# Local attention of a four-block network: odd heads' stacks moved to rows 64 to 114, and the two kinds of score products issued in turn

## The chip, the cores and the metric

The program runs on one core of one Trainium2 chip. The metric is the device time of one execution in microseconds (us), the median over several runs.

## What is computed

Four blocks in a row, each added to the residual `x` (8 sequences of 256 tokens, 256 channels, fp32) after a layer norm: a latent attention, a mixture of experts, a block-local attention, and a feed-forward with quantised weights. The change is in the third, 16 heads of 16 channels:

```python
x = x + _layernorm(_L1_attn_ref(_layernorm(x), Wq, bq, Wk, bk, Wv, bv))

def _local_attention(q, k, v):                      # blocks of 128 queries, 256 keys around each
    scores = einsum('nhbqd,nhbkd->nhbqk', qb, kb) / sqrt(d)
    probs = softmax(where(valid, scores, NEG))
    return einsum('nhbqk,nhbkd->nhbqd', probs, vb)

# the 62 tokens of largest query norm, with the first and the last, see all 256 keys instead
ctx = _local_attention(q, k, v).at[bn, bh, idx].set(g_ctx)
```

## The kernel before

The blocks run one after another. The local attention has two parts. `windowed_projections` computes the queries and keys as a sum of a high and a low fp32r part, stores them turned (channels on rows) into `qk_scratch` in device memory, finds the open tokens on VectorE (DVE) and stores two rows per head for them into `open_scratch`. It also loads the stacks of sequence 0. `windowed_heads` then works through 8 sequences of 16 heads.

A **stack** holds what one score product contracts over. `q_stack` and `k_stack` (three of each, a ring over the sequences, `RING = 3`) have one row per contracted term: 3 x 16 channel rows (high, low, high against high, high, low), two rows that open or close the halves of the keys (`STACK = 3 * HD + 2`, 50 rows), and a 51st row with the negative maximum of each query. Heads lie side by side in the free dimension. `load_stacks` (L1215 is its DMA) fills 16 rows of 8 heads with one DMA, six DMAs for a q and a k half; `load_open` (L1222) fills the two opening rows; 14 DMAs a sequence (`LOADS = 14`), all issued by SyncE (SP).

The work is written out by hand in **steps** of two heads, 8 steps a sequence; each engine walks `for s in ALL` and does at step `s` what is due at its lag. On TensorE (PE), at each step:

- `scores` (L1525), lag 0: per head two products `ws_ps` of 50 rows, 128 weight columns and 256 moving columns, queries on the output rows, so that DVE can take each query's maximum over the keys (`wtop`, L1609, one reduction per head). There are two banks, so head h+2 waits for the reduction of head h.
- `turned_scores` (L1547), lag 11 (`LST`): per head two products `wst_ps` of 51 rows, the same scores with keys on the output rows and the maximum subtracted by the 51st row. ScalarE (ACT) exponentiates both heads of a step at once (L1590, `wprobs`).
- every second step, lag 12: 16 products `wo_ps` (L1568) of probabilities and values, each 32 columns of weights wide, four of them side by side in the output rows; lag 14: two transposes back (L1574), which DVE divides by the row sums (L1614, L1616).
- once per sequence `turn_top` (L1535) transposes the 16 heads' maxima, ACT negates them (`wlowest`), and SP writes them by one DMA (L1497) into the 51st row of `q_stack`; `turned_scores` of that sequence waits for it.

Around the change the order on PE is

```python
for u in range(2):
    if p:
        scores(p[0], 2 * p[1] + u)
    if q:
        turned_scores(*q, u)
```

SP issues the loads of sequences 1 and 2 first, then for each sequence n the DMA of its maxima and the load of sequence n+2, which waits until `st_done` shows that the last wst products of sequence n-1 are issued and done. Twice per sequence DVE also takes the moments of the residual (L271 to L277), ahead of the next step's reductions in its queue.

Of the kernel before, what the change touches and what calls it, by code (L numbers as in the profile page):

```python
# [5 lines left out]
F32 = mybir.dt.float32  # L6
F32R = mybir.dt.float32r
# [1198 lines left out]

HALF = HEADS1 // 2
STACK = 3 * HD + 2

def load_stacks(sp, m, stack, of, half, n, done):

    hs = slice(half * HALF, (half + 1) * HALF)
# [6 lines left out]
def load_open(sp, m, stack, half, n, done):  # L1220

    sp.dma_start(stack[3 * HD:STACK, half * HALF:(half + 1) * HALF, :].bitcast(F32),  # L1222
                 m.io["open_scratch"][ds(n * HEADS1 + half * HALF, HALF), :, :].rearrange("h k t -> k h t")).then_inc(done, 16)

def windowed_projections(nc, m, a):
# [4 lines left out]
    with ExitStack() as ctx:  # L1231
# [29 lines left out]
        @block.sync  # L1261
        def _(sp):
            sp.wait_ge(flags_ready, 1)
            sp.dma_start(a["stacks"][1][3 * HD:STACK + 1, :, :].bitcast(F32),
                         flags[:, :].bitcast(F32).rearrange("k (o t) -> k o t", o=1).to_broadcast([3, HEADS1, T])
                         ).then_inc(stacks_in, 16)
# [24 lines left out]
            sp.wait_ge(stacks_in, 16 * (1 + 12 + 2))  # L1291
            for of in range(2):
                sp.wait_ge(stored[of][1], 64)

# [129 lines left out]
def windowed_heads(nc, m, a):  # L1424
# [3 lines left out]
    SCALE = HD ** -0.5  # L1428
    JOBS = HEADS1 + 1
    RING = 3  # L1430
    LOADS = 14
    LST, LPV, LCOPY, LBACK, LNORM, LSUM = 11, 12, 13, 14, 15, 16
    with ExitStack() as ctx:
        def sb(name, shape, dt=F32):
            return ctx.enter_context(nc.sbuf_tensor(name, shape, dt))
# [5 lines left out]
        ks = [a["stacks"][1]] + [sb(f"k_stack{r}", [STACK + 1, HEADS1, T], F32R) for r in range(1, RING)]  # L1441
# [35 lines left out]
        @block.sync  # L1477
        def _(sp):
            for r in range(1, RING):
                sp.dma_start(ks[r][3 * HD:STACK + 1, :, :].bitcast(F32),  # L1480
                             flags[:, :].bitcast(F32).rearrange("k (o t) -> k o t", o=1).to_broadcast([3, HEADS1, T])
                             ).then_inc(flags_in, 16)
# [30 lines left out]

        @block.tensor
        def _(pe):
            def scores(n, h):
                r, job = n % RING, n * JOBS + h
# [6 lines left out]
                for t in range(2):  # L1524
                    mm = pe.matmul(s_ps[job % 2][:, t, :], qs[r][0:STACK, h, t * P:(t + 1) * P], ks[r][0:STACK, h, :],  # L1525
                                   start=True, stop=True)
                mm.then_inc(s_done, 1)

            def turn_top(n):
                job = n * JOBS + HEADS1  # L1530
# [7 lines left out]
            def turned_scores(n, j, u):  # L1538
                g, r, h = n * PAIRS + j, n % RING, 2 * j + u
                if h == 0:  # L1540
                    pe.wait_ge(lowest_in[n % 2], 16 * (n // 2 + 1))
                    if n == 0:
                        pe.wait_ge(flags_in, 32)
                if u == 0:
                    wait(pe, exp_ready, g - 1)
                for k in range(2):
                    mm = pe.matmul(st_ps[g % 2][:, u, k, :], ks[r][0:STACK + 1, h, k * P:(k + 1) * P], qs[r][0:STACK + 1, h, :],  # L1547
                                   start=True, stop=True)
                if u == 1:
                    mm.then_inc(st_done, 1)  # L1550

            for s in ALL:
# [25 lines left out]
        def _(act):  # L1578
            for s in ALL:
                if (n := last(s, 1)) is not None:  # L1580
                    act.wait_ge(top_turned, n + 1)
                    if n >= 2:
                        act.wait_ge(lowest_in[n % 2], 16 * (n // 2))
# [42 lines left out]
def windowed_attention(nc, m):  # L1626

    with ExitStack() as ctx:
        def sb(name, shape, dt=F32, ctx=ctx):
# [1 line left out]

        a = dict(
            v=sb("wv", [P, NT, HEADS1, 2 * HD]),
            stacks=(sb("q_stack0", [STACK + 1, HEADS1, T], F32R), sb("k_stack0", [STACK + 1, HEADS1, T], F32R)),
            flags=sb("kflag_rounded", [3, T], F32R),
        )
        with ExitStack() as inner:
# [276 lines left out]
```

## Time and profile before

| | us |
|---|---|
| median of 3 runs | 1371.15 (1369.77 to 1375.61) |
| the profiled execution's own time | 1368.39 |
| its span in the profile | 1367.0 |
| PE busy | 1183.6 (87%) |
| DVE busy | 985.6 (72%) |
| ACT busy | 758.3 (55%) |
| DMA, mean over the span | 33 GB/s |

The profile lists, for one execution, when each instruction ran on each engine and what released it. PE stands for matrix products, PEld for the loads of their weights, which overlap them. A row's `x16` merges neighbouring instructions of one kind, and its time is from the start of the first to the end of the last; "mean ns" of a group is the mean duration of one, and where many overlap the sum of durations is larger than the busy time. The granted clock of PE is given in parts of its full 2.4 GHz. `ws_ps<-k_stack,q_stack 50*128 50x256` reads: weights of 50 rows and 128 columns, moving data of 50 rows and 256 columns. SPq rows are the issues of DMAs, not their transfer.

### The profile page before, as it was taken

The numbers are of one execution on the slowest core, as the hardware profiler recorded it, in microseconds if no ns is written. First come the engines' busy times: TensorE is split into PE (matmuls) and PEld (weight loads), VectorE is DVE, ScalarE is ACT, GpSimd is POOL, SyncE is SP. The second block draws the span as 40 slices with busy tenths as digits, with TensorE's granted clock in tenths as the row PEclk, the third lists the DMA queues.
The fourth block names the chain that finished last, engine by engine and source line by source line (L and its number), as shares of the span: only waits on it lengthen the run. The fifth ranks groups of instructions, "written<-read, shape, count | busy, mean of one in ns | idle before, by whom it ended". The sixth has DMA issues, their size and how long they took to land. (4 is left out here: it accounts for less than half of the span.)

```text
span 1367.0 us, 24208 instructions
## 1 busy us (share of the span) xinstructions
PE 1183.6 (87%) x7424; PEld 1020.3 (75%) x7424; DVE 985.6 (72%) x2352; ACT 758.3 (55%) x1741; POOL 420.8 (31%) x437
## 2 busy tenths in 40 slices
PE   3479999999999648999999999998774899996795
PEld 2369999999999547888888888887663666663684
DVE  4799999999999776667766776775564455553465
ACT  5367777777777564665665665665510343344543
POOL 4577777777777540001000100100200011012023
PEclk9799999999999868999999999999795555557897
DMA  5000000000000234000000000000388254520201
GB/s 208 1 1 1 0 0 0 0 0 0 0 0 0 60 115 139 0 0 2 0 0 0 0 0 0 0 0 0 107 226 95 33 68 48 72 25 2 74 15 46
DMA packets 27791, 45.76 MB, mean 33 GB/s; under 512 B 3308, under 2 KB 21247, under 8 KB 27263
## 3 DMA queue, kind: packets, MB, share of 16 engines
q1 hardware_dynamic: 27743, 45.17, 14.9%
q8 instruction: 24, 0.39, 0.1%
q14 instruction: 24, 0.20, 0.0%
HBM read 34.14 MB, written 10.75 MB: 33 GB/s over the span
## 5 line engine op out<-in xcount | busy, mean ns | idle before, releaser
L289 POOL TENSOR_TENSOR r_rstd<-r_ve,minus_half 128x2 f32<-128x2 f32 x24 | 17.4, 725 | 660.5 <-DVE r_ve L277 660.5
L394 PE MATMUL h_ps<-xt,up_w 128*128 (+1 forms) x384 | 166.7, 434 | 2.2 <-DVE up_w L1068 2.2
L732 POOL TENSOR_TENSOR probs<-probs,inv 128x256 f32<-128x256 f32 (+1 forms) x128 | 125.8, 1002 | 100.4 <-DVE inv L760 100.4
L395 PE MATMUL h_ps<-xt,up_w 128*128 (+1 forms) x384 | 150.6, 392 | 0.0
L396 PE MATMUL h_ps<-xt,up_w 128*128 (+1 forms) x384 | 150.3, 392 | 0.0
L811 DVE TENSOR_TENSOR qpart<-qb,trig 64x512 f32<-64x512 f32 x128 | 136.0, 1063 | 7.2 <-ACT qb L678 4.3
L1590 ACT ACTIVATE wprobs<-wst_ps 128x1024 f32<-128x1024 f32 x64 | 65.5, 1025 | 112.6 <-PE wst_ps L1547 112.6
L1609 DVE TENSOR_REDUCE wtop<-ws_ps 128x2 f32<-128x512 f32 x128 | 86.4, 691 | 47.1 <-PE ws_ps L1525 47.1
L716 ACT ACTIVATE probs<-probs,neg 128x128 f32<-128x128 f32 (+1 forms) x256 | 113.9, 460 | 2.3 <-DVE neg L781 2.3
L1525 PE MATMUL ws_ps<-k_stack,q_stack 50*128 50x256 f32 x256 | 85.9, 442 | 29.9 <-PEq L1231 13.3
L394 PE MATMUL eo_ps<-down_w,h_parts 128*128 128x256 f32 x384 | 108.5, 282 | 1.1 <-DVE h_parts L1085 1.1
L395 PE MATMUL eo_ps<-down_w,h_parts 128*128 128x256 f32 x384 | 108.6, 283 | 0.0
L396 PE MATMUL eo_ps<-down_w,h_parts 128*128 128x256 f32 x384 | 108.3, 282 | 0.0
L1090 DVE TENSOR_TENSOR gated<-gated,h_ps 128x512 f32<-128x512 f32 x88 | 60.4, 686 | 62.5 <-ACT gated L1033 62.5
L1525 PEld LDWEIGHTS ws_ps<-k_stack,q_stack 50*128 50x128 f32 x256 | 65.0, 312 | 46.2 <-issue 22.2
L687 ACT CAST qr<-qsum 128x512 fp32r<-128x512 f32 x64 | 39.8, 621 | 106.6 <-DVE qsum L767 106.6
L1024 ACT CAST h_parts<-hid 128x512 fp32r<-128x512 f32 x96 | 59.6, 621 | 67.6 <-DVE hid L1080 60.8
L1085 DVE TENSOR_TENSOR h_parts<-hid,h_parts 128x512 fp32r<-128x512 f32 x96 | 66.5, 693 | 33.8 <-ACT h_parts L1024 33.8
L1033 ACT COPY gated<-h_ps 128x512 f32<-128x512 f32 x88 | 51.5, 585 | 69.9 <-PE h_ps L396 69.9
L748 POOL TENSOR_TENSOR qsum<-qb,trig 128x512 f32<-128x512 f32 x64 | 83.9, 1310 | 6.2 <-ACT qb L678 6.2
L394 PEld LDWEIGHTS h_ps<-xt,up_w 128*128 128x128 f32 x384 | 73.6, 192 | 16.0 <-DVE up_w L1068 2.4
L396 PEld LDWEIGHTS h_ps<-xt,up_w 128*128 128x128 f32 x384 | 72.5, 189 | 16.3
(210 smaller groups left out, 3800.8 us busy)
## 6 DMA issues: line engine op xcount, KB each, us to landing
experts_raw<-in_experts SPq DMA_DIRECT2D x12, 768.0 KB, 4.2
qk_scratch<-wqk SPq DMA_DIRECT2D x16, 512.0 KB, 4.0
q_stack<-qk_scratch SPq DMA_DIRECT2D x48, 128.0 KB
k_stack<-qk_scratch SPq DMA_DIRECT2D x48, 128.0 KB
codes<-in_codes SPq DMA_DIRECT2D x1, 2304.0 KB, 8.9
x_res<-in_x SPq DMA_DIRECT2D x4, 512.0 KB, 5.9
wd_raw<-in_wd SPq DMA_DIRECT2D x1, 2048.0 KB, 10.6
wp_raw<-in_wp SPq DMA_DIRECT2D x1, 2048.0 KB, 15.0
```

Source lines behind the costliest of these rows:

```text
L394: pe.matmul(out, sh, mh, start=start and k == 0, stop=False, skip_group_check=True)
L395: pe.matmul(out, sh, ml, start=False, stop=False, skip_group_check=True)
L396: mm = pe.matmul(out, sl, mh, start=False, stop=stop and k == n - 1, skip_group_check=True)
L716: ins = act.activation(probs[:, j % 4, u, cols], probs[:, j % 4, u, cols], ACT.Exp, bias=neg[:, j % 4, 2 * u + t:2 * u + t + 1], scale=SCA ...
L732: ins = pool.tensor_tensor(probs[:, j % 4, :, cols], probs[:, j % 4, :, cols], inv[:, j % 4, t:4:2].rearrange("p (u o) -> p u o", o=1).to_ ...
L748: pool.tensor_tensor(qsum[:, r, :].rearrange("p (u t) -> p u t", u=2), qb[:, r, :].rearrange("p (u t) -> p u t", u=2), cos, ALU.mult).then ...
L811: ins = dve.tensor_tensor(qpart[a:a + 64, :].rearrange("p (u t) -> p u t", u=2), qb[z:z + 64, r, :].rearrange("p (u t) -> p u t", u=2), w[ ...
L1085: dve.tensor_tensor(h[:, r, 1, :], hid[:, r, :], h[:, r, 0, :].bitcast(F32), ALU.subtract).then_inc(h_low, 1)
L1090: dve.tensor_tensor(gated[:, r, :], gated[:, r, :], h1_ps[r][:, :], ALU.mult).then_inc(product_ready, 1)
L1525: mm = pe.matmul(s_ps[job % 2][:, t, :], qs[r][0:STACK, h, t * P:(t + 1) * P], ks[r][0:STACK, h, :], start=True, stop=True)
L1590: act.activation(probs[:, g % 4].rearrange("p u k t -> p (u k t)"), st_ps[g % 2].rearrange("p u k t -> p (u k t)"), ACT.Exp, scale=SCALE). ...
L1609: dve.tensor_reduce(top[:, n % 2, :, h], s_ps[(n * JOBS + h) % 2][:, :, :], AX.X, ALU.max).then_inc(top_ready, 1)
```

## The change

The stacks become tiles of 128 rows with 8 heads side by side in place of 51 rows with 16: head 2j lies on rows 0 to 50, head 2j+1 on rows 64 to 114 (`ODD = 64`), both at free position j. Every DMA that fills a stack, its flags or its 51st row is split in two, one per half of the rows, each with half the heads. On PE the two products of `scores` and of `turned_scores` are no longer issued in pairs but one ws and one wst in turn, and the wst products belong to the other parity than the ws products beside them.

```diff
+ODD = P // 2
...
+    pairs = HALF // 2
+    hs = slice(half * pairs, (half + 1) * pairs)
     for j, part in enumerate(((0, 1, 0), (0, 0, 1))[of]):
-        sp.dma_start(stack[j * HD:(j + 1) * HD, hs, :].bitcast(F32),
-                     m.io["qk_scratch"][of, part, half, :, ds(n * T, T)].rearrange("(h d) t -> d h t", h=HALF)
+        heads = m.io["qk_scratch"][of, part, half, :, ds(n * T, T)].rearrange("(h u d) t -> u d h t", h=pairs, u=2)
+        for u in range(2):
+            sp.dma_start(stack[ODD * u + j * HD:ODD * u + (j + 1) * HD, hs, :].bitcast(F32), heads[u]).then_inc(done, 16)
...
-    LOADS = 14
+    LOADS = 28
...
-        qs = [a["stacks"][0]] + [sb(f"q_stack{r}", [STACK + 1, HEADS1, T], F32R) for r in range(1, RING)]
+        qs = [a["stacks"][0]] + [sb(f"q_stack{r}", [P, HALF, T], F32R) for r in range(1, RING)]
...
-                sp.dma_start(qs[n % RING][STACK:STACK + 1, :, :].bitcast(F32), lowest[:, n % 2, :].bitcast(F32)
-                             ).then_inc(lowest_in[n % 2], 16)
+                for u in range(2):
+                    at = u * ODD + STACK
+                    sp.dma_start(qs[n % RING][at:at + 1, :, :].bitcast(F32), lowest[u:HEADS1:2, n % 2, :].bitcast(F32)
+                                 ).then_inc(lowest_in[n % 2], 16)
...
+            def scores(n, h, t):
+                r, job, rows = n % RING, n * JOBS + h, slice(ODD * (h % 2), ODD * (h % 2) + STACK)
+                mm = pe.matmul(s_ps[job % 2][:, t, :], qs[r][rows, h // 2, t * P:(t + 1) * P], ks[r][rows, h // 2, :],
+                               start=True, stop=True)
...
+            def turned_scores(n, j, u, k):
+                g, r, rows = n * PAIRS + j, n % RING, slice(ODD * u, ODD * u + STACK + 1)
+                mm = pe.matmul(st_ps[g % 2][:, u, k, :], ks[r][rows, j, k * P:(k + 1) * P], qs[r][rows, j, :],
+                               start=True, stop=True)
+                if u == 0 and k == 1:
                     mm.then_inc(st_done, 1)
...
                 for u in range(2):
                     if p:
-                        scores(p[0], 2 * p[1] + u)
+                        scores_free(p[0], 2 * p[1] + u)
                     if q:
-                        turned_scores(*q, u)
+                        turned_free(*q, u == 0)
+                    for t in range(2):
+                        if p:
+                            scores(p[0], 2 * p[1] + u, t)
+                        if q:
+                            turned_scores(*q, 1 - u, t)
```

The waits that stood inside `scores` and `turned_scores` are now in `scores_free` and `turned_free`, both ahead of the four products that follow.

On PE, at a step of the middle of the stage just after the maxima of a sequence are turned, the products stood like this before (`ws_ps` and `wst_ps` are the two kinds of scores, the numbers their banks or the stack of the ring; the numbers behind a tile name count buffers):

```order
L1535 MATMUL ws_ps0<-ident,wtop 128x128 x2
L1525 MATMUL ws_ps1<-k_stack1,q_stack1 128x256 x2
L1547 MATMUL wst_ps1<-q_stack2,k_stack2 128x256 x2
L1525 MATMUL ws_ps0<-k_stack1,q_stack1 128x256 x2
L1547 MATMUL wst_ps1<-q_stack2,k_stack2 128x256 x2
```

and now at the same place:

```order
L1547 MATMUL ws_ps0<-ident,wtop 128x128 x2
L1536 MATMUL ws_ps1<-k_stack1,q_stack1 128x256
L1561 MATMUL wst_ps1<-q_stack2,k_stack2 128x256
L1536 MATMUL ws_ps1<-k_stack1,q_stack1 128x256
L1561 MATMUL wst_ps1<-q_stack2,k_stack2 128x256
L1536 MATMUL ws_ps0<-k_stack1,q_stack1 128x256
L1561 MATMUL wst_ps1<-q_stack2,k_stack2 128x256
```

The same products are issued, but every ws product now has a wst product of the other row half behind it, and the second ws of a head comes two places later than before.

On SP, at the start of the stage, the end of the load of sequence 2 and the DMAs of the maxima (`wlowest`) stood like this:

```order
L1222 DMA q_stack2<-open_scratch 2x8x256
L1215 DMA q_stack2<-qk_scratch 16x8x256 x3
L1215 DMA k_stack2<-qk_scratch 16x8x256 x3
L1222 DMA q_stack2<-open_scratch 2x8x256
L1497 DMA q_stack0<-wlowest 1x16x256
```

and now:

```order
L1227 DMA q_stack2<-open_scratch 2x4x256 x2
L1219 DMA q_stack2<-qk_scratch 16x4x256 x6
L1219 DMA k_stack2<-qk_scratch 16x4x256 x6
L1227 DMA q_stack2<-open_scratch 2x4x256 x2
L1506 DMA q_stack0<-wlowest 1x8x256 x2
```

The order of SP is the same, and each of its DMAs has become two with half the heads each.

## Rows read from the trace of the kernel before

**Rows 1.** Page, parts 1 and 2: busy time, and the clock in 40 slices.

```profile
PE 1183.6 (87%) x7424; PEld 1020.3 (75%) x7424; DVE 985.6 (72%) x2352; ACT 758.3 (55%) x1741; POOL 420.8 (31%) x437
...
PEclk9799999999999868999999999999795555557897
```

**Rows 2.** Busy time by stretch: length, engines (x instructions), clock, DMA share, GB/s.

```profile
1103.24:1128.41 25.17, 23.97 (x139) 16.67 (x138) 14.98 (x37) 10.60 (x15) 3.04 (x5) 0.57 0.54 65
1128.41:1154.97 26.56, 25.93 (x139) 18.05 (x138) 15.08 (x37) 10.60 (x15) 3.05 (x5) 0.50 0.52 62
```

**Rows 3.** Timeline of one section: start, us, engine, line, operation, [idle before].

```profile
1108.41 0.79 PE L1525 MATMUL ws_ps<-k_stack,q_stack 50*128 50x256 f32 x2
...
1109.24 0.69 DVE L1609 TENSOR_REDUCE wtop<-ws_ps 128x2 f32<-128x512 f32 x1 [0.19 <-PE ws_ps L1525]
1109.43 0.62 PE L1525 MATMUL ws_ps<-k_stack,q_stack 50*128 50x256 f32 x2
...
1111.57 0.62 PE L1547 MATMUL wst_ps<-q_stack,k_stack 51*128 51x256 f32 x2
...
1112.12 1.93 PE L1568 MATMUL wo_ps<-wprobs,wv 128*32 128x256 f32 x16
...
1114.61 0.79 PE L1525 MATMUL ws_ps<-k_stack,q_stack 50*128 50x256 f32 x2
```

**Rows 4.** Groups, 1028 to 1256 us: line, operation, xcount, busy, mean ns, idle.

```profile
L1609 DVE TENSOR_REDUCE wtop<-ws_ps 128x2 f32<-128x512 f32 x128 | 86.4, 691 | 47.1 <-PE ws_ps L1525 47.1
L1525 PE MATMUL ws_ps<-k_stack,q_stack 50*128 50x256 f32 x256 | 85.9, 442 | 29.9 <-PEq L1231 13.3 <-DMA q_stack<-open_scratch 9.2 <-DVE wtop L1609 7.3
...
L1590 ACT ACTIVATE wprobs<-wst_ps 128x1024 f32<-128x1024 f32 x64 | 65.5, 1025 | 112.6 <-PE wst_ps L1547 112.6
...
L1568 PE MATMUL wo_ps<-wprobs,wv 128*32 128x256 f32 x512 | 56.8, 588 | 3.8 <-ACT wprobs L1590 3.8
```

**Rows 5.** Timeline where ws products run alone, first sequence.

```profile
1033.91 1.29 DVE L1609 TENSOR_REDUCE wtop<-ws_ps 128x2 f32<-128x512 f32 x2 [0.28 <-PE ws_ps L1525]
...
1034.66 1.39 PE L1525 MATMUL ws_ps<-k_stack,q_stack 50*128 50x256 f32 x4 [0.18 <-DVE wtop L1609]
```

**Rows 6.** Timeline, DVE and PE, around the two statistics of a sequence.

```profile
1122.76 1.28 DVE L1609 TENSOR_REDUCE wtop<-ws_ps 128x2 f32<-128x512 f32 x2
...
1125.50 1.93 PE L1568 MATMUL wo_ps<-wprobs,wv 128*32 128x256 f32 x16
...
1129.75 1.28 DVE L1609 TENSOR_REDUCE wtop<-ws_ps 128x2 f32<-128x512 f32 x2
```

**Rows 7.** Busy time of three stretches, and SP's issues of stack loads.

```profile
989.00:996.00 7.00, 7.00 (x37) 6.09 (x35) 3.43 (x5) 3.08 (x5) 0.00 (x0) 1.00 0.80 301
1031.50:1062.80 31.30, 13.81 (x40) 9.69 (x40) 12.87 (x20) 1.66 (x2) 0.00 (x0) 0.50 0.92 106
1111.50:1125.00 13.50, 12.87 (x71) 8.93 (x70) 7.71 (x19) 5.74 (x10) 0.88 (x2) 0.50 1.01 120
...
1043.04 2.88 SPq L1215 DMA_DIRECT2D q_stack<-qk_scratch  x3
...
1110.52 1.25 SPq L1215 DMA_DIRECT2D q_stack<-qk_scratch  x3
```

**Rows 8.** Timeline: PE's first wst products and what they waited for.

```profile
1063.58 0.79 PE L1547 MATMUL wst_ps<-q_stack,k_stack 51*128 51x256 f32 x2 [6.52 <-DMA q_stack<-wlowest]
```

**Rows 9.** Stretches and timeline rows at the full clock.

```profile
1104.00:1107.00 3.00, 2.43 (x23) 1.89 (x25) 2.93 (x9) 1.60 (x3) 0.90 (x2) 1.00 0.03 8
...
1233.60:1250.60 17.00, 13.04 (x131) 8.11 (x130) 6.00 (x28) 12.39 (x18) 3.20 (x6) 1.00 0.01 2
...
1105.32 0.50 PE L1525 MATMUL ws_ps<-k_stack,q_stack 50*128 50x256 f32 x2 [0.57 <-DVE wtop L1609]
...
1238.80 1.07 PE L1568 MATMUL wo_ps<-wprobs,wv 128*32 128x256 f32 x16 [0.64 <-ACT wprobs L1590]
...
1240.17 1.01 PEld L1547 LDWEIGHTS wst_ps<-q_stack,k_stack 51*128 51x128 f32 x8 [0.17 <-ACT wprobs L1590]
```

More of the change, by code:

```diff
@@ L1208, with load_open @@
 STACK = 3 * HD + 2
+ODD = P // 2
 def load_stacks(sp, m, stack, of, half, n, done):
-    hs = slice(half * HALF, (half + 1) * HALF)
+    pairs = HALF // 2
+    hs = slice(half * pairs, (half + 1) * pairs)
     for j, part in enumerate(((0, 1, 0), (0, 0, 1))[of]):
-        sp.dma_start(stack[j * HD:(j + 1) * HD, hs, :].bitcast(F32),
-                     m.io["qk_scratch"][of, part, half, :, ds(n * T, T)].rearrange("(h d) t -> d h t", h=HALF)
+        heads = m.io["qk_scratch"][of, part, half, :, ds(n * T, T)].rearrange("(h u d) t -> u d h t", h=pairs, u=2)
+        for u in range(2):
+            sp.dma_start(stack[ODD * u + j * HD:ODD * u + (j + 1) * HD, hs, :].bitcast(F32), heads[u]).then_inc(done, 16)
+def load_open(sp, m, stack, half, n, done):
+    pairs = HALF // 2
+    heads = m.io["open_scratch"][ds(n * HEADS1 + half * HALF, HALF), :, :].rearrange("(h u) k t -> u k h t", u=2)
+    for u in range(2):
+        sp.dma_start(stack[ODD * u + 3 * HD:ODD * u + STACK, half * pairs:(half + 1) * pairs, :].bitcast(F32), heads[u]
                      ).then_inc(done, 16)
-def load_open(sp, m, stack, half, n, done):
-    sp.dma_start(stack[3 * HD:STACK, half * HALF:(half + 1) * HALF, :].bitcast(F32),
-                 m.io["open_scratch"][ds(n * HEADS1 + half * HALF, HALF), :, :].rearrange("h k t -> k h t")).then_inc(done, 16)
 def windowed_projections(nc, m, a):
@@ L1263, in _ @@
             sp.wait_ge(flags_ready, 1)
-            sp.dma_start(a["stacks"][1][3 * HD:STACK + 1, :, :].bitcast(F32),
-                         flags[:, :].bitcast(F32).rearrange("k (o t) -> k o t", o=1).to_broadcast([3, HEADS1, T])
-                         ).then_inc(stacks_in, 16)
+            for u in range(2):
+                sp.dma_start(a["stacks"][1][ODD * u + 3 * HD:ODD * u + STACK + 1, :, :].bitcast(F32),
+                             flags[:, :].bitcast(F32).rearrange("k (o t) -> k o t", o=1).to_broadcast([3, HALF, T])
+                             ).then_inc(stacks_in, 16)
             def store(of, c):
@@ L1290, in _ @@
                 load_open(sp, m, a["stacks"][0], half, 0, stacks_in)
-            sp.wait_ge(stacks_in, 16 * (1 + 12 + 2))
+            sp.wait_ge(stacks_in, 16 * 2 * (1 + 12 + 2))
             for of in range(2):
@@ L1438, in sem @@
             return semaphore(nc, ctx, name)
-        qs = [a["stacks"][0]] + [sb(f"q_stack{r}", [STACK + 1, HEADS1, T], F32R) for r in range(1, RING)]
-        ks = [a["stacks"][1]] + [sb(f"k_stack{r}", [STACK + 1, HEADS1, T], F32R) for r in range(1, RING)]
+        qs = [a["stacks"][0]] + [sb(f"q_stack{r}", [P, HALF, T], F32R) for r in range(1, RING)]
+        ks = [a["stacks"][1]] + [sb(f"k_stack{r}", [P, HALF, T], F32R) for r in range(1, RING)]
         v, flags = a["v"], a["flags"]
@@ L1479, in _ @@
             for r in range(1, RING):
-                sp.dma_start(ks[r][3 * HD:STACK + 1, :, :].bitcast(F32),
-                             flags[:, :].bitcast(F32).rearrange("k (o t) -> k o t", o=1).to_broadcast([3, HEADS1, T])
-                             ).then_inc(flags_in, 16)
+                for u in range(2):
+                    sp.dma_start(ks[r][ODD * u + 3 * HD:ODD * u + STACK + 1, :, :].bitcast(F32),
+                                 flags[:, :].bitcast(F32).rearrange("k (o t) -> k o t", o=1).to_broadcast([3, HALF, T])
+                                 ).then_inc(flags_in, 16)
             def load(n):
@@ L1496, in _ @@
                 sp.wait_ge(lowest_ready, n + 1)
-                sp.dma_start(qs[n % RING][STACK:STACK + 1, :, :].bitcast(F32), lowest[:, n % 2, :].bitcast(F32)
-                             ).then_inc(lowest_in[n % 2], 16)
+                for u in range(2):
+                    at = u * ODD + STACK
+                    sp.dma_start(qs[n % RING][at:at + 1, :, :].bitcast(F32), lowest[u:HEADS1:2, n % 2, :].bitcast(F32)
+                                 ).then_inc(lowest_in[n % 2], 16)
                 if RING <= n + 2 < NSEQ:
@@ L1515, in _, with scores_free @@
         def _(pe):
-            def scores(n, h):
-                r, job = n % RING, n * JOBS + h
+            def scores_free(n, h):
+                r = n % RING
                 if h == 0 and n >= 1:
@@ L1523, in scores @@
                     wait(pe, top_ready, n * HEADS1 + (h - 1 if h else 0))
[L1524 to L1527, printed above, removed]
+            def scores(n, h, t):
+                r, job, rows = n % RING, n * JOBS + h, slice(ODD * (h % 2), ODD * (h % 2) + STACK)
+                mm = pe.matmul(s_ps[job % 2][:, t, :], qs[r][rows, h // 2, t * P:(t + 1) * P], ks[r][rows, h // 2, :],
+                               start=True, stop=True)
+                if t == 1:
+                    mm.then_inc(s_done, 1)
             def turn_top(n):
@@ L1536, in turn_top, with turned_free @@
                 mm.then_inc(top_turned, 1)
[L1538 to L1541, printed above, removed]
+            def turned_free(n, j, first):
+                g = n * PAIRS + j
+                if first and j == 0:
+                    pe.wait_ge(lowest_in[n % 2], 32 * (n // 2 + 1))
                     if n == 0:
-                        pe.wait_ge(flags_in, 32)
-                if u == 0:
+                        pe.wait_ge(flags_in, 64)
+                if first:
                     wait(pe, exp_ready, g - 1)
[L1546 to L1549, printed above, removed]
+            def turned_scores(n, j, u, k):
[3 more added lines that the diff above has]
+                if u == 0 and k == 1:
                     mm.then_inc(st_done, 1)
@@ L1582, in _ @@
                     if n >= 2:
-                        act.wait_ge(lowest_in[n % 2], 16 * (n // 2))
+                        act.wait_ge(lowest_in[n % 2], 32 * (n // 2))
                     act.activation(lowest[:, n % 2, :], s_ps[(n * JOBS + HEADS1) % 2][0:HEADS1, 0, :], ACT.Copy, scale=-1.0
@@ L1633, in windowed_attention @@
             v=sb("wv", [P, NT, HEADS1, 2 * HD]),
-            stacks=(sb("q_stack0", [STACK + 1, HEADS1, T], F32R), sb("k_stack0", [STACK + 1, HEADS1, T], F32R)),
+            stacks=(sb("q_stack0", [P, HALF, T], F32R), sb("k_stack0", [P, HALF, T], F32R)),
             flags=sb("kflag_rounded", [3, T], F32R),
```

## The prediction

> **What bounds the kernel now.** I read the page first [rows 1]. TensorE is busy for 87% of the span, but an average says little about a program of stages: what the reader should see is the line of the granted clock, which stands at or near its full 2.4 GHz through most of the span and at half of it (1.2 GHz) for about six slices in a row, slices 31 to 36. So I asked for busy times by stretch, one per sequence of the local attention [rows 2]. Two of the seven stand there: one of the two with a mean clock of 0.57, and one of the five at 0.50. From 1063.6 to 1233.2 us PE is busy for 94 to 98% of a sequence's 25.2 to 26.6 us, DVE for 57 to 60% and ACT for about 41%, at a granted clock of 0.50 to 0.57. This stage is bound by TensorE at half clock.
>
> The timeline shows the rhythm [rows 3]. I call the piece from one first ws product after the back-turning to the next a section: two steps, four heads, 16 score products (8 ws, 8 wst), the 16 probability-times-value products of L1568 and two transposes of L1574. One takes 1108.41 to 1114.61, 6.20 us: 3.71 us of scores (1108.41 to 1112.12) and 2.49 us for the rest. In the scores five groups of two products start between 1109.43 and 1111.57, one every 0.428 us, about 0.213 us a product, and no wait on DVE or ACT stands on these rows. DVE, for its part, waited 47.1 us for ws products [rows 4]. So shorter score products count in full until another chain takes over.
>
> **What the change does to a section.** Nothing is removed: products, reductions, exponentials and bytes stay. It moves each odd head to rows 64 to 114, and issues a ws product on one half of the rows and then a wst product on the other. Whether the array then runs both at once is not in this trace for rows. For columns it is: the 16 products of L1568, each 32 columns wide, have a mean duration of 588 ns and yet fill only 1.93 us [rows 3, 4], so about five are under way at a time, against 1.3 (442 ns times 256 over 85.9 us) for ws. The bounds of a pair of score products are therefore 0.213 us (both at once) and 0.427 us (as now). I take 0.213 us.
>
> Then PE is no longer the chain that decides inside a section; the ring of two ws banks is. Its pieces: from a ws product that starts after a pause to its own reduction 0.83 us (1108.41 to 1109.24), the reduction 0.69 us [rows 3]; and from the stretch in which the first sequence's ws products run without wst, two reductions back to back 1.29 us, and 0.06 us from the end of the first to the ws that needs its bank (1033.91 plus 0.69 to 1034.66) [rows 5]. With the first ws of a section at 0: reduction of head 0 from 0.83 to 1.52; head 2's ws at 1.58; reduction 1 done at 2.12; head 3's ws at 2.18; its second pair at 2.39; L1568 follows the last wst product by 0.34 us (the second of the two at 1111.57 starts 0.21 later, L1568 at 1112.12), so at 2.73; plus the unchanged 2.49 us: **5.22 us against 6.20**. The exponential of this section's first step, which L1568 waits for, starts when its wst are done at 1.1 us and lasts 1.03 us [rows 4], so ACT covers.
>
> Twice per sequence the statistics of the residual stand ahead of the reductions on DVE [rows 6]. In one section the first reduction starts at 1122.76, 1.96 us after that section's ws (1114.61 plus 6.19); the same chain gives L1568 at 3.85 and a section of 6.34 us. In the other it starts at 1129.75, 1.34 us after the sequence's first ws at 1128.41, where the stretch of [rows 2] begins, and the turning of the maxima adds 0.42 us (2.91 instead of 2.49 from 1125.50 to 1128.41): 6.14 us. A sequence: 2 x 5.22 + 6.34 + 6.14 = 22.9 us. From 1077.0 to 1233.2 six sequences take 156.2 us, two of 25.2 and 25.7 and four of 26.0 to 26.6; six of 22.9 take 137.4, 18.8 less, and the 13.4 us before them, two sections, give 1.7: **20.5 us less**. The last 22.8 us have no ws and are paced by ACT's waits for wst and L1568; I give them nothing. The projections and the quantised feed-forward have none of the changed products.
>
> **The DMAs.** Every stack load becomes two of half its size: 28 per sequence for 14, the same bytes and the same 1 KB rows. Three places could feel it. (1) At the stage's start SP issues the loads of sequences 1 and 2 one behind another, 28 DMAs and now 56, and the 16 KB of the lowest maxima behind them; PE waits for that until 1063.58 [rows 8]. From 1031.5 to 1062.8 the DMA engines move 106 GB/s, and SP issues three in 1.25 us while their queue has room and three in 2.88 when it is full [rows 7]: bytes bound it, not issues. Bounds for 28 more: nothing, or 0.42 us each, 12 us. I take 1 us, near nothing, since with 56 issues at 0.42 us (24 us) SP is still done before the data. (2) Ahead of the open_scratch store stand six k_stack issues, now twelve: bounds 0 and 6 x 0.42 = 2.5 us, taken 0.5, since each is half as long. (3) In the steady state the load of the sequence after next is released at 1110.52, by the last wst of a sequence, and needed at 1128.41, 17.9 us later. I take the row at 1110.52 for the release and the end of the stretch at 120 GB/s, 1125.0, for its last bytes [rows 7], 14.5 us. In the new rhythm the slack falls from 3.4 us to about 0.5: three sections of which one is long, less the first step, is some 15 us. It is what is late next, and I give it nothing.
>
> Here the Trainium skill speaks (SBUF — State Buffer, section "Door 1: The DMA port swizzle"). The row first: the loads onto 16 rows run at 120 GB/s, the stores from all 128 rows shortly before at 301 [rows 7]. The page says that a transfer over rows 0 to 15 reaches only four of 16 ports, about 109 GB/s, which agrees. It also says that row +64 lies on another port, but that two DMAs side by side at rows 0 and 64 gained only 6%: by it the loads stay as they are, and by the ports alone they would halve. No run here shows which.
>
> **The clock.** It was 1.00 over 1104 to 1107 [rows 9], just after L1568, the transposes and the turning of the maxima, all over 128 rows, had come one behind another at the sequence's start; one later stretch also has 0.57 for its mean, the others 0.50; and it was 1.00 from 1233.6 to 1250.6, where no ws products are left. A section at 2.4 GHz by the same chain: ws after a wait to its reduction 0.54 us (0.50 long at 1105.32, plus 0.04), head 2's ws at 1.29, reductions 0 and 1 done at 1.83, head 3's ws at 1.89, L1568 at 2.2, and 1.37 us from there to the next products (1238.80 to 1240.17): 3.57 us, 1.65 less than at 1.2 GHz. Bounds: no section more, or nearly all 26 (below). I take three, 5 us, near the low end since only two rises are seen before the tail now.
>
> **The sum.** 20.5 - 1.5 + 5.0 = 24 us less than the profiled execution's 1368.4: 1344.4. The median of the runs shown is 2.8 us above that execution; the middle between the two bases gives **1346 us**.
>
> **The rivals.**
> *Weight loads take turns.* A product needs 128 columns of weights. At 2.4 GHz eight wst loads fill 1.01 us, 0.125 each, and at that clock a product of 256 columns takes half of 0.213 [rows 9]; at 1.2 GHz two ws products last 0.79 us after a wait and 0.62 when the weights were there before [rows 3], so a load costs 0.17. If the loads of both halves share one path, a pair costs 0.34 us, not 0.213: head 0's reduction 0.12 later, head 2's and 3's too, a section of about 5.6 us, 12 us less in all after the DMAs: 1358 us. For it: durations that do not shrink with 50 rows. Against: L1568's products, each with its own load, are not held up by them. The Trainium skill (TensorE: Matmul & The Clock Gate, "LDWEIGHTS") has a load cost its columns, not its rows; no run here has separated two row halves.
> *The clock stays up.* With the same 1.1 and 0.9 us for the two long sections a sequence takes 4 x 3.57 + 2.0 = 16.3 us and outruns the loads: 14.5 us needed, 3 x 3.57 + 1.1 less a first step of 0.9, 10.9, there, so 3.6 us of waiting in each of five sequences, 19.9 us each. All of it gives 1330, half of it 1337 us.
> *The rows do not run together.* Then it doesn't do what it says. The order ws, wst, ws, wst delays each ws pair's end by 0.21 us. A bank is then free 0.62 + 0.04 + 0.21 + 0.69 + 0.06 = 1.62 us after its ws began, and wanted at 1.71, so nothing is lost but 0.1 us at each section's first head: with the DMAs' 1.5 us, 1370 to 1374, no change. Against: L1568's concurrency by columns.
> *The loads become the bound, slower.* If a DMA costs its issue under load (0.96 us, a third of 2.88) and not its bytes, a load takes 28 x 0.96 = 27 us against 15 available: each of five sequences waits 12 us and ends 9 us longer than now, and the start grows by 20 us, about 1430 us. It binds from 0.54 us per DMA (15 us over 28) and costs more than the packing gives from about 0.66 (18.5 us over 28). Against: three issues in 1.25 us when the queue has room.
> *Faster loads.* If the two halves of the rows take data side by side, the start's 31.3 us at 106 GB/s shrink, at most to the 301 of the 128-row stores, 20 us less; with half of that, about 1336 us. Against: a load already alternates between rows 0 to 15 and 16 to 31 and gets 120. The page above would have it at 6%.
>
> **Chances.** Forecast 0.44 (1339 to 1353); weight loads in turn 0.16 (1353 to 1362); clock up for half or more 0.16 (1322 to 1339); no concurrency 0.11; loads as the bound 0.08; faster loads 0.05. The range 1326 to 1364 leaves out no concurrency, the binding loads and the far end of the clock case, 0.2 in all. A measurement here can tell 0.5%, 7 us, from no change; faster by more than that is the forecast with the cases of weight loads, clock and faster loads, 0.81, of which 0.01 falls short: 0.80. Within 0.5%: 0.12. Slower: 0.08.
>
> **What would show it.** The ws and wst products of a section in two blocks with idle PE between them and a wait for DVE's wtop ahead of head 2 and head 3; L1568 2.7 us after the section's first ws; a section of 5.2 us at 0.50. A pair every 0.34 us would be the first rival, every 0.43 the third. A PE wait on the stack loads at each sequence's first ws means that the loads bind; a granted clock near 1.0 in the stretches of [rows 2] is the second rival. I am wrong if PE stays 95% busy there.

## The result, and the profile after

The changed kernel takes **1332.7 us** (median of 4 runs, 1331.1 to 1335.1), the kernel before 1370.5 beside it: ratio 0.972, 95% interval 0.969 to 0.975. The profiled execution took 1332.61 us with a span of 1330.6, against 1368.39 and 1367.0. The forecast was 1346, the range 1326 to 1364 held it.

Page, parts 1 and 2, against [rows 1]:

```profile
PE 1128.4 (85%) x7424; PEld 968.2 (73%) x7424; DVE 981.1 (74%) x2352; ACT 757.8 (57%) x1741; POOL 420.8 (32%) x437
...
PEclk9789999999999956999999999999888568786897
```

The slices at half clock are broken up. Of the 36.4 us less in the span 33.9 lie between the first wst product and the last turning of the maxima. Busy time by stretch, first that whole piece of the kernel before, then of the changed one, then two of its sequences against [rows 2]:

```profile
1063.58:1233.23 169.65, 164.49 (x900) 115.31 (x901) 95.59 (x219) 68.99 (x96) 17.37 (x28) 0.52 0.41 49
```

```profile
1060.61:1196.40 135.79, 106.99 (x903) 60.72 (x904) 92.20 (x220) 69.05 (x96) 17.39 (x28) 0.75 0.23 61
...
1094.19:1113.93 19.74, 12.71 (x140) 7.46 (x139) 15.63 (x43) 10.96 (x16) 3.84 (x7) 0.99 0.31 84
1113.93:1135.59 21.66, 17.67 (x139) 9.82 (x139) 13.79 (x32) 10.59 (x15) 2.26 (x4) 0.68 0.27 75
```

PE was busy for 97% of the piece and is now for 79%; the mean clock went from 0.52 to 0.75, so half of the piece runs at 2.4 GHz, since 0.75 is the middle of 0.5 and 1.0. I call this piece the long stretch below. The start of the stage, up to the first wst product, fell from 35.2 to 32.4 us; the 22.8 us after the long stretch stayed 22.8.

Timeline of a section at 1.2 GHz, against [rows 3] (only PE, PEld and DVE rows are kept), and the starts of two sections at 2.4 GHz, one behind the other:

```profile
1078.12 0.58 PE L1536 MATMUL ws_ps<-k_stack,q_stack 50*128 50x256 f32 x1
1078.12 0.28 PEld L1561 LDWEIGHTS wst_ps<-q_stack,k_stack 51*128 51x128 f32 x1
1078.12 0.58 PE L1561 MATMUL wst_ps<-q_stack,k_stack 51*128 51x256 f32 x1
...
1078.29 0.33 PEld L1536 LDWEIGHTS ws_ps<-k_stack,q_stack 50*128 50x128 f32 x1
1078.29 0.33 PEld L1561 LDWEIGHTS wst_ps<-q_stack,k_stack 51*128 51x128 f32 x1
...
1078.95 1.29 DVE L1628 TENSOR_REDUCE wtop<-ws_ps 128x2 f32<-128x512 f32 x2 [0.19 <-PE ws_ps L1536]
...
1079.70 0.58 PE L1536 MATMUL ws_ps<-k_stack,q_stack 50*128 50x256 f32 x1 [0.36 <-DVE wtop L1628]
...
1080.30 0.58 PE L1536 MATMUL ws_ps<-k_stack,q_stack 50*128 50x256 f32 x1
...
1081.02 1.93 PE L1587 MATMUL wo_ps<-wprobs,wv 128*32 128x256 f32 x16
...
1083.51 0.58 PE L1536 MATMUL ws_ps<-k_stack,q_stack 50*128 50x256 f32 x1
...
1098.62 0.38 PE L1536 MATMUL ws_ps<-k_stack,q_stack 50*128 50x256 f32 x1
...
1102.31 0.38 PE L1536 MATMUL ws_ps<-k_stack,q_stack 50*128 50x256 f32 x1
```

In the long stretch a ws and a wst product start within 10 ns of each other, but for one group right at its start that stands 33 ns apart; their weight loads do the same (1078.29). The section takes 5.39 us for 6.20, and 3.69 at the full clock. Groups, 1028 to 1256 us, against [rows 4]:

```profile
L1628 DVE TENSOR_REDUCE wtop<-ws_ps 128x2 f32<-128x512 f32 x128 | 82.6, 687 | 36.0 <-PE ws_ps L1536 35.9
L1536 PE MATMUL ws_ps<-k_stack,q_stack 50*128 50x256 f32 x256 | 69.8, 400 | 57.6 <-DVE wtop L1628 25.4
...
L1609 ACT ACTIVATE wprobs<-wst_ps 128x1024 f32<-128x1024 f32 x64 | 65.4, 1023 | 71.8 <-PE wst_ps L1561 71.8
```

TensorE now waits 25.4 us for VectorE's maxima (7.3 before), and for stack loads four times, 9.5 us: 5.0 at the stage's start, 4.5 in the long stretch (before it was 9.2 us, all of it at the start [rows 4]).

### The profile page after: what moved, and what is told of

It reads as the page before. It is cut to its first block and busy times, and to the rows that moved or that the text cites. A ratio compares the mean times of both kernels' runs of the same rounds, so it can differ in the third digit from the quotient of the medians.

```text
span 1330.6 us, 24370 instructions
## 1 busy us (share of the span) xinstructions
PE 1128.4 (85%) x7424; PEld 968.2 (73%) x7424; DVE 981.1 (74%) x2352; ACT 757.8 (57%) x1741; POOL 420.8 (32%) x437
## 5 line engine op out<-in xcount | busy, mean ns | idle before, releaser
L1536 PE MATMUL ws_ps<-k_stack,q_stack 50*128 50x256 f32 x256 | 69.8, 400 | 57.6 <-DVE wtop L1628 25.4
L1628 DVE TENSOR_REDUCE wtop<-ws_ps 128x2 f32<-128x512 f32 x128 | 82.6, 687 | 36.0 <-PE ws_ps L1536 35.9
L1536 PEld LDWEIGHTS ws_ps<-k_stack,q_stack 50*128 50x128 f32 x256 | 48.5, 248 | 79.8 <-DVE wtop L1628 39.4
## 6 DMA issues: line engine op xcount, KB each, us to landing
wd_raw<-in_wd SPq DMA_DIRECT2D x1, 2048.0 KB, 10.7
wp_raw<-in_wp SPq DMA_DIRECT2D x1, 2048.0 KB, 15.1
```

The source lines that it names most:

```text
L1536: mm = pe.matmul(s_ps[job % 2][:, t, :], qs[r][rows, h // 2, t * P:(t + 1) * P], ks[r][rows, h // 2, :], start=True, stop=True)
L1628: dve.tensor_reduce(top[:, n % 2, :, h], s_ps[(n * JOBS + h) % 2][:, :, :], AX.X, ALU.max).then_inc(top_ready, 1)
```

## The experiments

All are timed in 3 rounds; a ratio is to the kernel before.

**1. The layout without the order.**

```diff
-                if u == 0 and k == 1:
+                if u == 1 and k == 1:
...
                         if p:
                             scores(p[0], 2 * p[1] + u, t)
+                    for t in range(2):
                         if q:
-                            turned_scores(*q, 1 - u, t)
+                            turned_scores(*q, u, t)
```

The first two lines only move the signal that a step's wst products are done to what is now the last of them; experiment 2 has them too.

> The new layout (odd heads on rows 64 to 114, all transfers in two halves) with the products in the order of before: the two products of a ws block, then the two of the wst block of the same head, both on the same rows. Theory A (side by side issue is what saves): nearly all of the gain goes, 1370 us within 5; a section takes 6.2 us at 1.2 GHz as before, a product 0.42 us. Theory B (the layout alone lets products of the two halves of the rows overlap at the borders between blocks, since a block of head 2j and the next of head 2j+1 lie on different rows): one border in two, about 0.2 us of each head pair at 1.2 GHz, 64 pairs: some 10 us off, 1355 to 1360.

1347.4 us, ratio 0.982 (0.977 to 0.988): some 63% of the gain is there without the alternation (45 to 82% by the interval). Theory A is wrong, and B's 10 us are too small. PE in its timeline:

```profile
1195.04 0.81 PE L1536 MATMUL ws_ps<-k_stack,q_stack 50*128 50x256 f32 x4
1195.63 0.64 PE L1561 MATMUL wst_ps<-q_stack,k_stack 51*128 51x256 f32 x4
1196.62 0.79 PE L1536 MATMUL ws_ps<-k_stack,q_stack 50*128 50x256 f32 x2 [0.35 <-DVE wtop L1629]
...
1197.22 0.58 PE L1536 MATMUL ws_ps<-k_stack,q_stack 50*128 50x256 f32 x1
...
1198.37 1.93 PE L1588 MATMUL wo_ps<-wprobs,wv 128*32 128x256 f32 x16
```

Four ws products last 0.81 us where two took 0.79 [rows 3]: the block of the odd head, issued four products behind that of the even one, starts 14 ns after it, ahead of three products that were issued before it. It lies on other rows and its bank is free; experiment 2 shows that the rows are the condition. Only in the second step, where head 3's ws waits for its bank, do the halves run apart: L1588 comes at 3.33 us (2.90 with the alternation), a section takes 5.81. The alternation saves 0.42 us in a section at 1.2 GHz and 0.23 in one at 2.4 (3.69 for 3.92). An estimate from these for the 26 sections of the long stretch, 77% of whose time stands at 1.2 GHz here: 10 of the 14.7 us between the two kernels. The clock may account for the rest, which no run separates: its mean over the long stretch is 0.61 here and 0.75 with the alternation. This 0.61 is itself above the 0.52 of before, although the issue order is that of before.

**2. The order without different rows in a pair.**

```diff
-                            turned_scores(*q, 1 - u, t)
+                            turned_scores(*q, u, t)
```

> The order alternates ws and wst as in the changed kernel, but both products of a pair lie on the same rows (wst of the same parity as ws). Theory A (different rows are what lets them run together): no pair overlaps, a product every 0.42 us at 1.2 GHz, 1370 us within 6. Theory B (a product of ws overlaps with one of wst because they write different banks or because the weight load of one hides under the other): time near the changed kernel's 1333.

1353.2 us, ratio 0.986 (0.981 to 0.991), between the theories. In its trace a ws and a wst of one head follow each other by 0.21 to 0.38 us, never together, but the even and the odd head's blocks again start 14 ns apart. Head 2's ws comes at 1.79 us and not 1.58, since the pair of ws products is stretched: 6.02 us a section.

```profile
1080.82 0.59 PE L1536 MATMUL ws_ps<-k_stack,q_stack 50*128 50x256 f32 x2
1081.20 0.43 PE L1561 MATMUL wst_ps<-q_stack,k_stack 51*128 51x256 f32 x2
...
1082.61 0.58 PE L1536 MATMUL ws_ps<-k_stack,q_stack 50*128 50x256 f32 x1 [0.56 <-DVE wtop L1628]
...
1086.84 0.59 PE L1536 MATMUL ws_ps<-k_stack,q_stack 50*128 50x256 f32 x2
```

So different rows are the condition, as theory A says. That nothing would be gained was the wrong conclusion from it: the heads of a step still lie on both halves.

**3. The split of the transfers alone**, in the kernel before.

```diff
-    hs = slice(half * HALF, (half + 1) * HALF)
...
+        for u in range(2):
+            sp.dma_start(stack[j * HD:(j + 1) * HD, half * HALF + u:(half + 1) * HALF:2, :].bitcast(F32), heads[u]).then_inc(done, 16)
...
-    LOADS = 14
+    LOADS = 28
```

> The kernel before, layout and order untouched, with each stack transfer split into one of the even and one of the odd heads (28 of 64 KB for 14 of 128 KB), both onto the same rows 0 to 49. Theory A (the prediction: the split costs 1.5 us at most): 1371 to 1373, loads of a sequence 13 to 15 us long. Theory B (issue at 0.45 us per transfer now bounds the load, and waits for stacks come in): 10 us or more slower, 1380 and above. At the start of the stage the first wst product shows it as well: 1063.6 us before, 1060.6 in the changed kernel; if the split itself or more, smaller transfers made that start earlier, it is at 1061 here too.

1372.4 us, ratio 1.000 (0.998 to 1.002): the split costs nothing that can be told. Its long stretch beside that of experiment 1, which has the same number of transfers and other rows:

```profile
1064.09:1234.08 169.99, 164.70 (x900) 115.26 (x901) 95.53 (x219) 68.99 (x96) 17.46 (x28) 0.52 0.25 49
```

```profile
1062.11:1213.45 151.34, 133.00 (x902) 84.35 (x900) 92.18 (x220) 69.49 (x96) 17.40 (x28) 0.61 0.19 55
```

The start, first ws to first wst, takes 35.6 us here, 33.0 in experiment 1 and 35.2 in the kernel before: the rows shorten it, by 7%, not the split. A single sequence's load shows it too: its bytes arrive in 14.0 to 15.1 us here and in 12.9 to 13.6 in experiment 1, but before the split they took 13.5 to 13.8, so next to nothing is left of it. The Trainium skill (SBUF — State Buffer, "Can I just issue two DMAs to hit both halves?") has 6% for two transfers at rows 0 and 64; with one issuing queue the 7% of the start is near it.

**4. Two issuing queues**: SP issues the transfers to rows 0 to 49, ACT those to rows 64 to 113.

```diff
+            for n in (1, 2):
+                for go in odd_loads(n):
+                    go()
...
+                    if q[1] == PAIRS - 1 and q[0] + RING < NSEQ:
+                        late = odd_loads(q[0] + RING)
+                    for go in late[:2]:
+                        go()
+                    late = late[2:]
```

> The changed kernel with the transfers to rows 64 to 113 issued by ACT and those to rows 0 to 49 by SP. Theory A (the load is bound by the issue, 28 x 0.45 = 12.6 us on one queue): a sequence's load takes 7 to 9 us instead of 13 to 15, the waits of TensorE for stacks (9.5 us in the changed kernel) go, and the start of the stage, where 56 transfers are issued in 29 us, is about 8 to 12 us shorter: 1333 - 9 - 10 = 1314 us. Theory B (bytes or the descriptors of 16 rows bound it, as 120 GB/s before with twice the size in half the transfers suggests): a load stays at 12 us or more, 1333 within 4.

1334.8 us, ratio 0.974 (0.969 to 0.979): as the changed kernel. Start, long stretch and one sequence:

```profile
1052.44:1195.74 143.30, 113.31 (x902) 62.87 (x903) 92.34 (x220) 68.74 (x96) 17.40 (x28) 0.71 0.37 58
1083.58:1106.82 23.24, 17.61 (x139) 9.45 (x138) 14.51 (x38) 10.56 (x15) 3.05 (x5) 0.72 0.45 71
1025.29:1052.44 27.15, 14.78 (x47) 10.30 (x48) 14.21 (x22) 1.66 (x2) 0.47 (x1) 0.50 0.81 123
```

On the loads A has the direction, not the size: the start is 5 us shorter (27.2 us for 32.4) and not 8 to 12, a sequence's bytes arrive in 10.1 to 10.7 us for 12.7 to 13.7 and not in 7 to 9, and only the start still waits for a stack. So with one queue the issue bounds a load, and with two something else does, which no run here names: the 28 issues are done in 6.4 to 7.6 us. On the time A is wrong: the long stretch is 7.5 us longer. ACT's issues stand ahead of its exponentials, PE's waits for the exponentials before the wo products double, from 4.7 to 9.2 us, and the clock's mean is lower. How much of the 7.5 is which, this run does not tell.

**5. All later steps one step earlier** (LST 10 for 11, the five others with it).

> The changed kernel with every lag of the later steps smaller by one (LST 10 for 11 and so on), so that the turned scores of a sequence end one step (two heads) earlier and its stacks are free for the load of the third sequence after it one step, 2 to 2.7 us, earlier. Theory A (waits for stacks, 9.5 us in the changed kernel, are late releases): they go, sequences of 19.7 us for 21.5 in every second one: 1333 - 7 = 1326 us, and the pipeline is one step shorter, 1 to 2 us more. Theory B (what the load waits take the clock gives back, as in the kernel with two issue queues, which had 3.5 us less of such waits and a load 3 us shorter, and still took 23 us for a sequence where this one takes 21): 1331 to 1335.

1343.5 us, ratio 0.978 (0.975 to 0.981), slower than the changed kernel, which neither theory has. The waits for stacks in the long stretch are gone, and another took their place:

```profile
L1547 PE MATMUL ws_ps<-ident,wtop 128*128 128x128 f32 x16 | 4.8, 398 | 13.9 <-DVE wtop L1628 13.9
```

It was 0.9 us. VectorE and TensorE at the end of a sequence in the timeline:

```profile
1116.81 0.21 DVE L1633 RECIPROCAL winv<-wo_ps 128x8 f32<-128x8 f32 x1 [1.79 <-PE wo_ps L1593]
...
1117.26 0.74 DVE L271 BATCH_NORM_STATS2 r_stats<-x_res 128x6 f32<-128x256 f32 x2
...
1118.46 1.28 DVE L1628 TENSOR_REDUCE wtop<-ws_ps 128x2 f32<-128x512 f32 x2
1119.81 0.44 PE L1547 MATMUL ws_ps<-ident,wtop 128*128 128x128 f32 x2 [1.93 <-DVE wtop L1628]
```

One step earlier, the reciprocals and the statistics of x stand ahead of a sequence's last two maxima instead of behind them, and the turning waits. The long stretch is 149.6 us at 0.67.

**6. Both 4 and 5.**

> The changed kernel with both the two issue queues and the smaller lags. Theory A (ACT's 14 issues of 0.45 us in three steps of a sequence delay its exponentials, which made the kernel with two queues slower in its steady state; a step more of distance does not mend that): no better than the smaller lags alone, 1325 to 1335. Theory B (loads as a whole were the limit): 1318 to 1322, since the start is 8 us shorter and no stack is waited for.

1344.2 us, ratio 0.979 (0.975 to 0.982). No better than 5 alone, as A says, but both are far over its 1325 to 1335. The turning waits 1.9 to 2.3 us in each sequence from the third on, as in 5.

**7. Shorter reductions** (the maximum over half of the keys).

```diff
-s_ps[(n * JOBS + h) % 2][:, :, :], AX.X, ALU.max
+s_ps[(n * JOBS + h) % 2][:, :, 0:P], AX.X, ALU.max
```

> The changed kernel with the maximum taken over 128 of each 256 keys, so that a reduction takes about 0.4 us instead of 0.69 (it leaves out half of the scores). Theory A (the ring of two ws banks and the 0.69 us reduction set the section in every state of the clock, as the prediction has it): the second ws of a section comes 0.3 us earlier for each pair of heads: a section at 1.2 GHz 4.8 us for 5.4, at 2.4 GHz 3.1 for 3.7, the waits for wtop (25 us) mostly gone: 1315 us or below if the loads follow. Theory B (the products themselves or the stack loads bound it): sections as before, 1328 to 1333.

1325.9 us, ratio 0.966 (0.963 to 0.968). The reduction takes 422 ns, and sections go to 4.95 us at 1.2 GHz and 3.26 at 2.4 (5.39 and 3.69), so the ring holds the section at either clock. But the waits for stacks grow from 9.5 to 24.5 us and keep most of it: the sequences from the third on still last 18.7 to 20.9 us (19.7 to 21.7 in the changed kernel).

**8. Three ws banks.**

```diff
-        s_ps = [ctx.enter_context(nc.psum_tensor(f"ws_ps{k}", [P, 2, T], F32)) for k in range(2)]
+        s_ps = [ctx.enter_context(nc.psum_tensor(f"ws_ps{k}", [P, 2, T], F32)) for k in range(3)]
...
-        o_ps = [ctx.enter_context(nc.psum_tensor(f"wo_ps{k}", [P, 2, T], F32)) for k in range(2)]
+        o_ps = [ctx.enter_context(nc.psum_tensor(f"wo_ps{k}", [P, 2, T], F32)) for k in range(1)]
...
-    LST, LPV, LCOPY, LBACK, LNORM, LSUM = 11, 12, 13, 14, 15, 16
+    LST, LPV, LCOPY, LBACK, LNORM, LSUM = 11, 12, 12, 13, 14, 15
```

> The changed kernel with three ws banks for two and one wo bank for two (the copy of the context and the transposes back one step earlier each, so that one wo bank does). Nothing of the computation is left out. Theory A (the ring of two ws banks is what leaves TensorE idle in the sections): ws runs one reduction ahead, the section at 1.2 GHz goes from 5.4 towards 4.4 us and the waits for wtop from 25 us to under 8: 1315 to 1322 us, less what the stack loads then take back. Theory B (VectorE's own time, or the reduction of a sequence's last heads and the turn behind it): 1328 to 1333. Theory C (one wo bank makes TensorE wait for VectorE's products with the reciprocals): waits for wo_ps appear, 1335 or more.

1323.2 us, ratio 0.965 (0.962 to 0.967). Theory A, with C's wait beside it:

```profile
L1536 PE MATMUL ws_ps<-k_stack,q_stack 50*128 50x256 f32 x256 | 62.7, 384 | 39.9 <-DMA q_stack<-open_scratch 14.6 <-PEq L1236 12.5 <-issue 10.0
L1587 PE MATMUL wo_ps<-wprobs,wv 128*32 128x256 f32 x512 | 46.0, 490 | 15.1 <-DVE branch L1635 7.7 <-ACT wprobs L1609 7.3
L1547 PE MATMUL ws_ps<-ident,wtop 128*128 128x128 f32 x16 | 4.7, 391 | 9.5 <-DVE wtop L1628 9.5
```

The wait of ws for maxima is 2.8 us for 25.4. The wait for stacks grows to 14.6 us in its place, and the turning waits as in 5.

**9. Three banks, the wo products a step later** (lags 11, 13, 13, 14, 15, 16).

> Three ws banks and one wo bank, with the wo products one step later instead of the copies and transposes one step earlier (lags 11, 13, 13, 14, 15, 16 for 11, 12, 12, 13, 14, 15), so that VectorE's products with the reciprocals fall in the same steps as in the changed kernel. Theory A (the 9.5 us of waits before the turn of wtop in the kernel with three banks come from those products, ahead of the last reductions of a sequence): the waits of the turn fall to about 1 us and the time from 1323 to about 1316 to 1320. Theory B (the stack loads hold the sequence at about 20 us whatever the section does: release two steps into a sequence, 13.5 us of load, then the next sequence): the wait turns up for the stacks instead, 1321 to 1325.

1320.6 us, ratio 0.964 (0.960 to 0.968), not to be told from 8, and between the two forecasts. The waits of the turning fall to 7.0 us, not to 1, and those for stacks rise to 26.6 us, which is theory B's mechanism.

**10. The same with four stacks for three.**

```diff
-    RING = 3
+    RING = 4
...
-                if RING <= n + 2 < NSEQ:
+                if 3 <= n + 2 < NSEQ:
```

> The same with four stacks of q and of k for three (the half as wide stacks of the new layout leave room for them), the load for a sequence issued a whole sequence ahead, so that no load waits for a release. Theory B of the run before (the load bounds it): no waits for stacks after the start, a sequence of 16 to 18 us instead of 20, 1300 to 1310 us. Rival (the clock takes it back: with fewer waits it stays at 1.2 GHz, as with two issue queues): sequences of 19 to 20 us, 1315 to 1323.

**1310.1 us**, ratio 0.955 (0.953 to 0.957), the fastest of all, as theory B of run 9 has it. Its long stretch and one sequence:

```profile
1061.68:1174.96 113.28, 92.10 (x887) 54.91 (x887) 88.68 (x221) 70.35 (x96) 16.35 (x28) 0.84 0.27 73
...
1105.64:1123.09 17.45, 13.77 (x139) 8.08 (x138) 13.85 (x37) 11.18 (x17) 3.35 (x6) 0.90 0.37 94
```

The clock did not take it back; it is higher than in the changed kernel. Of the waits for stacks 2.0 us are left in the long stretch.

**11. Four stacks alone.**

> The changed kernel with four stacks for three and nothing else. Theory A (its 9.5 us of waits for stacks are lost time): 1325 us. Theory B (what the waits take the clock gives back, as two issue queues showed): 1330 to 1336, with a lower share of the stage at 2.4 GHz than 0.5.

1329.9 us, ratio 0.970 (0.968 to 0.972), which overlaps the changed kernel's. The long stretch is 132.4 us for 135.8 at 0.78 for 0.75: the 4.5 us of waits in it were worth about 3. B's lower clock did not come.

**12. Three banks in the kernel before** (one wo bank, lags as in 9).

> The kernel before with three ws banks and one wo bank (lags 11, 13, 13, 14, 15, 16), layout and order untouched. Theory A (before the change TensorE's own products fill a section of 6.2 us and the ring is no bound, 7.3 us of waits for wtop in all): 1364 to 1372 us. Rival (the ring held it as well): 1355 or less, and then the gain of the third bank has nothing to do with the products side by side.

1378.1 us, ratio 1.005 (1.003 to 1.007): the third bank is worth nothing there, theory A, and the time is 6 us over its range. The long stretch is as long as before and has PE busy throughout and no rise of the clock:

```profile
1063.80:1233.11 169.31, 169.31 (x885) 117.58 (x885) 95.73 (x219) 71.11 (x96) 17.07 (x28) 0.50 0.41 49
```

What is lost lies behind it, from the last turning to the last wo products, where the clock does not rise either and which takes 29.4 us for 20.1:

```profile
1233.11:1262.56 29.45, 28.24 (x156) 15.76 (x157) 7.12 (x32) 15.39 (x21) 4.31 (x8) 0.50 0.01 1
```

This is not peculiar to the third bank. In the profiled execution of experiment 3, which has two banks and took 1377.3 us against its median of 1372.4, the same piece stands at 0.50 too and takes as long:

```profile
1234.09:1263.54 29.45, 27.04 (x156) 15.41 (x155) 6.62 (x30) 14.18 (x21) 3.95 (x7) 0.50 0.00 1
```

What decides whether the clock rises there, no run here shows.

## Why the prediction was right, and which term was off

**The section.** Its steps hold. Measured in the timeline above, predicted in brackets: first reduction at 0.83 us (0.83), head 2's ws at 1.58 (1.58), head 3's at 2.18 (2.18), L1587 at 2.90 (2.73), section 5.39 (5.22). The missing 0.17 is the weight load of the second pair after a wait, 0.38 us behind the first pair and not 0.21; the prediction knew this load from [rows 3] and left it out here. At 2.4 GHz 3.57 was predicted, 3.69 measured. Experiments 7, 8 and 12 show that the ring of two ws banks decides, and only since the products run side by side.

**Six and a half sequences.** No sequence of the changed kernel stands at 1.2 GHz from end to end, but experiment 4, which issues the same products in the same order, has both long sections there, the one with the branch's statistics and the turning and the one with the statistics of x:

```profile
1099.89:1106.83 6.94, 5.46 (x39) 3.24 (x38) 4.51 (x14) 3.34 (x5) 2.15 (x3) 0.50 0.16 24
1129.71:1135.59 5.88, 5.13 (x35) 2.88 (x34) 3.84 (x11) 2.68 (x4) 0.90 (x2) 0.50 0.01 3
```

With two of 5.39 that makes 23.6 us a sequence, 22.9 predicted. An estimate from it: 6.5 x 23.6 = 153 us, 16 less than the 169.65 of before; predicted 20.5. The 4 us between are the 0.17 us in each of 26 sections.

**The clock is the mis-sized term.** "I take three, 5 us" was too little. The long stretch measured 135.8 us, another 17 below those 153, and 4.5 us of waits for stacks are in it, so by this estimate the clock gave some 22. I had argued from two rises in the trace of before, although the same text gave a reason for more. The rival that the clock stays up had 1337 for half of the sections at 2.4 GHz; half of the time is what came, and 1332.7 lies in that case's range (1322 to 1339), not in that of the forecast (1339 to 1353). The stated range of 1326 to 1364 held the result because it took this rival in. Two errors also met: the sections gave 4 us less than predicted, the clock some 17 more.

**The DMAs.** "I take 1 us" for the start should have been a gain of 2.8 us, by the rows and not by the split (3). The k_stack issues ahead of the open_scratch store cost nothing that can be told: the first ws comes at 1028.16 for 1028.37. The 120 GB/s onto 16 rows, which the prediction called in agreement, lie 10% above the 109 that the Trainium skill (SBUF — State Buffer, "Door 1: The DMA port swizzle") gives for rows 0 to 15. What was named as late next, the stack loads, did come late, for 4.5 us. That they bind at 0.96 us an issue is excluded: SP's row in the steady state,

```profile
1099.42 2.66 SPq L1219 DMA_DIRECT2D q_stack<-qk_scratch  x6
```

is 0.44 us for each of half the size; 28 of them fill the 13 us, so with one queue a load is now bound by its issue, which experiment 4 shows.

**The other rivals.** Weight loads do not take turns (1078.29 above). The Trainium skill (TensorE: Matmul & The Clock Gate, "LDWEIGHTS") has a load cost its columns; here two loads onto different row halves cost them once. That rows do not run together is out. The prediction credited the layout and the alternation together and did not ask what either does alone; the layout carries some 63%. (The new order puts the second ws of a head one place later, not two, as was said of the order under the change; the prediction's 0.21 us for it is right.)

## What to carry to other kernels

Products that fill half of the rows are worth laying out on both halves before any thought of their order; the order pays where a wait stands between the halves. Once they run together, look for the ring that paced nothing before (here banks, then stacks): the fourth stack alone gave 3 us, the third bank alone 10 to 12, both 23. A shift of a software pipeline by one step, where some of the work is due only every second step, changes what stands ahead of what on an engine, and can cost more than the wait it was meant for: here 13 us of waits before the turning, to save 4.5.

## What the runs showed that was not expected

TensorE does not start products in the order of issue when they lie on different halves of the rows: one on the other half started ahead of three earlier products, 14 ns after the first of them (experiments 1 and 2).

The granted clock does not follow the busy share. The kernel before with split transfers and experiment 1 issue the same products in the same order, on one half of the rows and on both; their long stretches stand at 0.52 and 0.61. With alternation it is 0.75, with shorter waits between (10) 0.84, and with the scores on one half and PE busy throughout (12) 0.50. Whether it is the rows or the overlap that brings it up is not shown here: no run changes the rows and keeps the overlap away. Nor do fewer waits explain it: experiment 4 has a lower mean (0.71) than the changed kernel with fewer waits for loads.
